# Turned maxima in the bank of their projection, and another order of the attention cycle

### What does this kernel compute?

```python
x = x + attn(layernorm(x), Wq, Wk, Wv, Wo)                      # self-attention, causal, rotary q and k
x = x + xattn(layernorm(x), ctx, Wq, bq, Wk, bk, Wv, bv, Wo, bo)  # cross-attention, no mask
x = x + ffn(layernorm(x), weight, weight_scale)                 # fp8-quantised linear layer
# x: (8, 256, 1024) f32; 32 query heads of 32, 8 key/value heads
scores = einsum(q, k) / sqrt(32);  attn = softmax(scores);  out = einsum(attn, v)
```

### Which lines change?

The maxima of a unit are turned into the bank that its query projection has left (the last unit's into bank 0 of the heads), and negated from there. A projection that takes such a bank waits for the negation, and so does the output projection for bank 0. The offsets of both stages change, and scores now stand behind the turn in a slot. The cycle on TensorE is now: maxima, values of the unit ahead, three projection slots, turn, scores, five projection slots. The order in which ScalarE and VectorE test for their steps in a slot is as it was.

```diff
--- before.py
+++ after.py
@@ -107,10 +107,10 @@
         self.slots = self.out[-1] + 1
 
 
-TIMES = [Offsets(high=9, low=10, maxes=12, turn=20, scores=24, pv=28, den=0, refine=2, high2=4, low2=7, out_from=4, out_step=3,
-                 second=lambda out: [85 + i for i in range(7)]),
-         Offsets(high=8, low=9, maxes=12, turn=19, scores=24, pv=28, den=0, refine=1, high2=4, low2=6, out_from=4, out_step=3,
-                 second=lambda out: [85 + i for i in range(6)])]
+TIMES = [Offsets(high=9, low=10, maxes=12, turn=15, scores=23, pv=29, den=1, refine=2, high2=4, low2=5, out_from=4, out_step=3,
+                 second=lambda out: [84 + i for i in range(7)]),
+         Offsets(high=8, low=9, maxes=12, turn=15, scores=23, pv=29, den=1, refine=2, high2=3, low2=4, out_from=4, out_step=3,
+                 second=lambda out: [84 + i for i in range(6)])]
 V_AT = [SLOT, 2 * SLOT]
 CONST_DMAS = 3
 CONSTS = 11
@@ -217,6 +217,10 @@
         by_block_of_heads = heads[:, :, :].rearrange("p g (b s) -> p g b s", s=S)
         obank = [acc[i][:, 0:T] for i in OUT_BANKS]
         dbank = [acc[i][:, T:2 * T] for i in OUT_BANKS]
+
+        def turned_bank(attn, u):
+
+            return bank(f"Q{attn}.{u}")[:, 0:T] if u < UNITS - 1 else heads[:, 0, 0:T]
 
         rope_in = sem("rope_in")
         const_in = sem("const_in")
@@ -721,7 +725,7 @@
                         dve.wait_ge(maxes_turned, n + 1)
 
                         at_least(dve, score_full, n - 1)
-                        nc.vector.tensor_scalar(mneg[n % 2][:, :], obank[n % 2], -1.0, None, ALU.mult).then_inc(neg_done, 1)
+                        nc.vector.tensor_scalar(mneg[n % 2][:, :], turned_bank(attn, k[0]), -1.0, None, ALU.mult).then_inc(neg_done, 1)
                     if (k := slot_task(sl, at.maxes)) is not None:
                         n = unit_of(attn, k[0])
 
@@ -841,6 +845,9 @@
 
                 w = weights(name, P) if k == 0 else [kt_view(h, P) for h in place(CHUNK[name])]
                 dst = take_bank(name) if k == 0 else bank(name)
+                if k == 0 and name[0] == "Q" and int(name[3:]) >= 2:
+
+                    pe.wait_ge(neg_done, unit_of(int(name[1]), int(name[3:]) - 1))
                 high, last = product(dst[:, 0:T], [h[:, k, :] for h in w], [h[:, k, :] for h in of_t],
                                      k == 0, k == KT - 1)
                 if k == 0:
@@ -867,6 +874,9 @@
                 for half in halves:
                     use = f"{name}.{2 * tt + half}"
                     dst = take_bank(use) if k == 0 else bank(use)
+                    if k == 0 and name[0] == "O" and tt == 0 and half == 0:
+
+                        pe.wait_ge(neg_done, unit_of(int(name[1]), UNITS - 1))
                     if k == 0 and name[0] == "O" and tt == 1 and half == 0:
 
                         pe.wait_ge(exp_done, unit_of(int(name[1]), UNITS) * 2)
@@ -919,17 +929,14 @@
                 n = unit_of(attn, u)
                 pe.wait_ge(max_out, (n + 1) * 2)
 
-                at_least(pe, on_lo, n - 1)
-                if u < 2:
-                    wait_drained(pe, f"V{attn}.{u}")
                 for tt in range(TT):
-                    last = nc.tensor.transpose(obank[n % 2][:, tt * P:(tt + 1) * P], mx[n % 2][:, tt, :], ident[:, :])
+                    last = nc.tensor.transpose(turned_bank(attn, u)[:, tt * P:(tt + 1) * P], mx[n % 2][:, tt, :], ident[:, :])
                 last.then_inc(maxes_turned, 1)
 
             def scores(attn, u):
 
                 causal, n, t = attn == 0, unit_of(attn, u), TILE[f"Q{attn}.{u}"]
-                pe.wait_ge(neg_done, n + 1)
+                pe.wait_ge(neg_done, n + 1 + (u == UNITS - 2))
 
                 pe.wait_ge(max_out, (n + 1 + (u < UNITS - 1)) * 2)
                 q = part[t % PARTS]
@@ -963,6 +970,10 @@
                 pe.wait_ge(exp_done, (n + 1) * 2)
 
                 at_least(pe, on_lo, n - 1)
+                if u == 0:
+
+                    for tt in range(TT):
+                        wait_drained(pe, f"V{attn}.{tt}")
                 column_groups(attn, n, obank[n % 2], lambda kt: v_sb[:, kt, HD * u:HD * (u + 1)])
                 column_groups(attn, n, dbank[n % 2], lambda kt: ones[:, :]).then_inc(pv_done, 1)
 
@@ -971,8 +982,6 @@
                 for sl in range(at.slots):
                     if (k := slot_task(sl, at.pv)) is not None:
                         pv_and_sums(attn, k[0])
-                    if (k := slot_task(sl, at.scores)) is not None:
-                        scores(attn, k[0])
                     if (k := slot_task(sl, 0, SLOT)) is not None:
                         project(f"Q{attn}.{k[0]}", k[1], ht)
                     if attn == 0 and sl + 1 in V_AT:
@@ -988,6 +997,8 @@
                         output_step(f"O{attn}", on, 1, at.second.index(sl))
                     if (k := slot_task(sl, at.turn)) is not None:
                         transpose_maxima(attn, k[0])
+                    if (k := slot_task(sl, at.scores)) is not None:
+                        scores(attn, k[0])
                     if sl in KEYS_AT[attn]:
                         copied_keys(KEYS_AT[attn][sl])
                     if (k := slot_task(sl, at.maxes)) is not None:
```

### What does the profiler show before the change?

One profiled execution on the slowest core, in us unless ns is written; L12 is line 12 of the kernel. 1 busy time (PEld: TensorE's weight loads), 2 busy tenths in 40 slices (PEclk: granted clock), 3 DMA queues, 4 the chain that ended last, 5 costly groups with the idle time before them and its releaser, 6 DMA issues.

```text
span 309.4 us, 6226 instructions; the slowest of 8 cores (302.8 to 309.4 us)
## 1 busy us (share of the span) xinstructions
PE 255.0 (82%) x2651; PEld 206.2 (67%) x2651; DVE 150.1 (49%) x288; ACT 112.5 (36%) x178; POOL 150.6 (49%) x81
## 2 busy tenths in 40 slices
PE   3799998889787789999898775866839799829995
PEld 3699896767675567789897555555525568627774
DVE  2916464654665342238555425334342322799731
ACT  1463413336524624113572555245342461201000
POOL 4577640365956323033479833633577494526120
PEclk9969999999999799999999999799787999968999
DMA  7994455210121100389643012050070004000012
GB/s 191 322 312 160 138 169 173 70 50 23 68 70 21 51 0 3 57 144 372 265 138 139 22 48 70 0 205 3 0 264 10 3 0 138 0 0 0 2 41 95
DMA packets 9119, 29.66 MB, mean 96 GB/s; under 512 B 1146, under 2 KB 1540, under 8 KB 9092
## 3 DMA queue, kind: packets, MB, share of 16 engines
q1 hardware_dynamic: 8496, 28.22, 28.6%
q10 hardware_dynamic: 596, 1.05, 0.9%
HBM read 28.22 MB, written 1.05 MB: 95 GB/s over the span
## 4 chain that ended last, share of the span: by engine, by line
PE 57%; DVE 23%; ACT 9%; issue 6%; DMA 2%; POOL 1%; SPq 0%; DVEq 0%; ACTq 0%
DVE mx L732 9%; PE acc L957 8%; PE acc L803 7%; PE heads L943 7%; PE acc L805 6%; PE acc L804 6%; PE heads L909 5%; ACT probs_a L503 3%; PE heads L803 3%; PE heads L804 3%; PE heads L805 2%; ACT probs_b L503 2%; DMA xres<-in_x 2%; DVE stats L581 2%; DVE xres L665 2%
## 5 line engine op out<-in xcount | busy, mean ns | idle before, releaser
L329 POOL TENSOR_TENSOR w_lo<-w_raw,w_hi 128x1024 fp32r<-128x1024 f32 x44 | 104.9, 2395 | 117.6 <-ACT w_hi L463 117.5
L732 DVE TENSOR_REDUCE mx<-heads 128x4 f32<-128x1024 f32 (+1 forms) x32 | 33.4, 1087 | 37.4 <-PE heads L909 26.1
L463 ACT ACTIVATE w_hi<-w_raw 128x1024 fp32r<-128x1024 f32 x44 | 45.8, 1054 | 12.4 <-DMA w_raw<-in_chunks 11.9
L803 PE MATMUL acc<-ht_hi,w_hi 128*128 128x256 f32 x144 | 44.8, 311 | 1.1 <-POOL w_lo L329 1.1
L804 PE MATMUL acc<-ht_hi,w_lo 128*128 128x256 f32 x144 | 41.0, 284 | 0.0
L805 PE MATMUL acc<-ht_lo,w_hi 128*128 128x256 f32 x144 | 40.8, 283 | 0.0
L803 PEld LDWEIGHTS acc<-ht_hi,w_hi 128*128 128x128 f32 x144 | 27.6, 192 | 7.1 <-issue 5.3
L943 PE MATMUL heads<-part,keys 32*128 32x256 f32 (+1 forms) x384 | 18.3, 295 | 15.4 <-DVE mx L732 15.4
L503 ACT ACTIVATE probs_a<-heads 128x1024 f32<-128x1024 f32 (+1 forms) x16 | 13.8, 915 | 41.7 <-PE heads L948 23.8
L804 PEld LDWEIGHTS acc<-ht_hi,w_lo 128*128 128x128 f32 x144 | 27.8, 193 | 0.2
L805 PEld LDWEIGHTS acc<-ht_lo,w_hi 128*128 128x128 f32 x144 | 27.7, 193 | 0.0
(11 more groups left out here) (188 smaller groups left out, 506.7 us busy)
## 6 DMA issues: line engine op xcount, KB each, us to landing
w_raw<-in_chunks SPq DMA_DIRECT2D x44, 512.0 KB, 4.8
xres<-in_x SPq DMA_DIRECT2D x4, 256.0 KB, 4.6
c_raw_lo<-in_ctx SPq DMA_DIRECT2D x2, 512.0 KB, 5.9
out_x<-xres ACTq DMA_DIRECT2D x4, 256.0 KB, 2.1
bo_sb<-in_bo SPq DMA_DIRECT2D x1, 512.0 KB, 9.9
c_raw_hi<-in_chunks SPq DMA_DIRECT2D x1, 512.0 KB, 5.3
c_raw_lo<-in_chunks SPq DMA_DIRECT2D x1, 512.0 KB, 7.1
h_raw_hi<-in_chunks SPq DMA_DIRECT2D x1, 512.0 KB, 4.9
```

The source lines that it names most:

```text
L329: tensor_tensor(lo, raw_place(c), hi.bitcast(FP32), ALU.subtract).then_inc(lo_split[PLACE[c]], 1)
L463: return nc.scalar.activation(dst, src, ACT.Copy)
L732: nc.vector.reduce_max(mx[n % 2][:, qt, :].rearrange("p (g d) -> p g d", d=HD)[:, :, 0], by_block_of_heads[:, :, qt, 0:nk], AX.X).then_inc ...
L803: high = nc.tensor.matmul(dst, left[0], right[0], start=first, stop=False)
```

### How long did it take before?

| | |
|---|---|
| median of 3 runs | 311.89 us |
| profiled execution | 311.23 us |
| its span, slowest core | 309.4 us (all cores 302.8 to 309.4) |
| mean granted clock, cores | 0.950 to 0.966 |
| TensorE busy | 255.0 us (82%) |
| VectorE, ScalarE, GpSimd busy | 150.1, 112.5, 150.6 us |

### What was expected?

The prediction took TensorE's fixed order to bound the kernel, a unit lasting its matmuls plus its stops. Its terms, 311.9 - 12 - 3 + 1 + 0 to 2, gave about 299 us, range 292 to 306.

### Did it help?

Change in run time: -4.1%.

The kernel with the change takes 299.34 us (median; runs from 299.18 to 302.1) against 312.3 us before, run beside it: ratio 0.9592, 95% interval 0.956 to 0.9625. The ratio leaves out one slow run of either kernel (302.1 us, and 323.53 us of the kernel before). The profiled execution took 299.18 us, the span of its slowest core is 297.4 us (all cores 292.7 to 297.4).

The account below looks back on a forecast made before the run.

Parts of the forecast that it names:

- both old waits: On TensorE: the 15.4 us waiting for maxima should go, and the 15.3 us for the output's low part goes.
- the maxima would then wait for their query tile: Cross-attention: the tile's chain ends 4.14 us after scores began, against 1.15 and 1.9 us of TensorE work; stop about 1.0 us.
- The unit of cross-attention: Cross-attention on TensorE: a unit should go from 11.2 to about 8.8 us, one new stop replacing 3.38 us of two.
- The gain of cross-attention: Cross-attention: of about 21 us of waits some 9 stay, 12 us saved, 2 to 4 us more with fewer slow stretches.
- The slow values: Slow stretches on TensorE, values taking 3.3 to 3.9 us instead of 1.9; 2 to 4 us saved if fewer.
- Self-attention was called even or 1 us worse: Self-attention units: a new stop of some 1.8 us equals the present ones together; no gain, perhaps 1 us lost.
- its scenario for the other side: Self-attention's single stop lowers the clock, the tail loses several us, cross-attention stays bound by ScalarE's chain: 312 us or little more.
- the sum: Whole kernel: 311.9 - 12 - 3 + 1 + 0 to 2 gives about 299 us.
- The end of each stage: End of both stages: about 1 us lost, since the seventh unit's scores wait for the last negation.
- The stop in self-attention: Self-attention: with a weight split before the query tile, its low part ends at 5.56 us against 3.8 us work; stop 1.8 us.

### Why was the prediction right, and where it missed?

The change makes the kernel 4.1% faster (312.3 to 299.34 us, ratio interval 0.956 to 0.9625), as forecast: about 299 us. The main cause is in cross-attention. TensorE there stood still twice in each unit, 2.02 us ahead of the turn, for the low part of an earlier unit's output, because the turn used that output's bank, and 1.36 us ahead of the scores, for the reduced maxima. After the change it stands still once, for 1.04 us, and a unit takes 8.51 us at full clock for 11.22, or for 12.75 where the clock had fallen. With cross-attention alone changed the kernel took 295.62 us against 311.13 us; with self-attention alone changed it took 313.5 us.

- That both old waits would go from the steady units: right. The waits for the reduced maxima fell from 15.4 to 3.3 us, those of the turn for the output's low part from 15.3 us to none.
- That the maxima would then wait for their query tile, split only behind the exponentials on ScalarE, for about 1.0 us: right, 1.04 us. With the tile's high part ahead of the exponentials the stop was 0.21 us and the kernel took 290.98 us against 311.13.
- The unit of cross-attention, put at 8.8 us: 8.51 us. I had counted TensorE's work about 0.3 us too high: busy time went from 7.84 us in a unit at full clock to 7.47 us. Why it fell was not looked into.
- The gain of cross-attention, put at 12 us by the waits and 2 to 4 us more for the clock: with that stage alone changed, 15.9 us (11.7 to 20.1). The five intervals between its first six scores, mean of the eight cores, went from 57.4 to 42.6 us. Of this 3.2 us is the clock: before, 16 of 32 of these units had a slow stretch (12.75 to 12.9 us for 11.22), after none had. The slow values had been read as 3.3 to 3.9 us; from their start to the next matmul they take 2.5 to 3.6 us.
- Self-attention was called even or 1 us worse for its stop, put at 1.8 us. The stop was 1.55 us and a unit at full clock 0.47 us shorter than before, so its steady units gained. The stage lost all the same: with it alone changed the kernel was 2.4 us slower, ratio 1.0036 at the least. The lower clock in steady units, which the prediction had only in its scenario for the other side, is not the reason: in that kernel 2 of 32 such units were slowed, and the five intervals took 49.4 us for 51.5. It does come with the whole change, where 11 of 32 such units took 11.5 us and the intervals took 51.1 us.
- What the sum left out is the filling of the two stages. With three slots alone between the first maxima and their turn, TensorE waits for the reduction there, and a projection waits for a negation. From the first maxima to the first scores it is 13.2 us for 11.5 in self-attention and 11.1 us for 7.8 in cross-attention.
- The end of each stage was put at about 1 us lost, since the scores of the seventh unit wait for the last negation. That wait is there, 0.52 us in either stage. The larger one was not named: the first output projection needs the bank of the last query tile and waits 2.64 us in self-attention and 2.15 us in cross-attention for that tile's low part. The last two intervals between scores became 2.2 us longer in self-attention (19.2 to 21.4 us), where the sixth ran at a granted clock of 0.77 (core 0). In cross-attention they became 3.8 us shorter (22.5 to 18.7), where an old stop of 3.65 us gave way to the one of 2.15 us.
- The stop in self-attention was laid to the weight split between the exponentials and the query tile: right. With the later splits one slot further on, the stop was 0.61 us, the unit 9.07 us, and the kernel took 292.26 us against 300.1 us for the whole change on the same chip.

So the mechanism of the gain was right, and that the sum met 299 us so closely is in part luck: the 5 us lost in filling were not in it, and against them stand the 3.8 us gained at the end of cross-attention, where a loss had been forecast. Why self-attention loses was mostly missed: not by the stop in its units, but by its filling and its end.

How the gain is divided within the change: with the new bank and the new place of turn and scores, but the values back before the maxima, the kernel took 300.67 us against 311.13 us (0.9576 to 0.9772), a unit of cross-attention 9.62 us. So turning the maxima early, into a bank that nobody else waits for, makes the larger part of a cross-attention unit's gain (11.22 to 9.62 us), and the values between maxima and turn the rest (to 8.51 us). In self-attention the values' new place cost time: its seven intervals between scores took 67.8 us with the values back and 72.5 us with the whole change, and for the whole kernel the intervals of the two ratios overlap. The place of the scores was not tried by itself. The bank and the slot of the turn were not tried one without the other, and by the programs they cannot be. With the old bank, the negation stands ahead of the low part of the same output bank in VectorE's program, and the turn would wait for that low part forever. With the new bank and the old slot of the turn (19 or 20), the projection that takes the bank at slot 16 would wait for a negation that stands behind it.

### What carries over to other kernels?

In a pipeline where every engine has one fixed order, price a new order by the chain that it brings next to the bottleneck, not by the waits that it takes away: the new stop here could be read beforehand from one unit of the old timeline (start of the scores to the end of the query tile's low part, less TensorE's work in between). Price the filling and the end of the pipeline by themselves: here filling the two stages took 5 us more, and that was in no term. A result that nobody needs for a while should not be parked in a buffer whose next release ends a long chain. Before shortening or lengthening stops on TensorE, look at the granted clock of each unit: here units with one stop of 1.48 to 1.55 us were slowed in 25 of 128 cases, and units with two short ones of nearly the same sum (0.56 and 0.95 us) in none.

### What did the runs show of the hardware that was not expected?

- One stop of 1.48 to 1.55 us in a unit of 10.0 us came with a granted clock of 0.85 in some units, where two stops of 0.56 and 0.95 us in 10.47 us had left it at 1.00. Over the eight cores of every kernel with that stop, 25 of 128 such units took 11.5 us (11 and 7 of 32 with the whole change, 2 with self-attention alone, 5 with the query tile ahead of the exponentials). Of the kernels without it none of 128 did, the stop of 0.61 us (units of 9.07 us) included. What decides which of the units with the stop are slowed is open.
- The low stretches begin while TensorE is at work: on core 0 after the change, a stop of 1.48 us ends at 61.58, and the values at 63.29 take 1.25 and 1.52 us for 0.86 and 0.83 us elsewhere. So a slow stretch of 1.5 us a unit is paid behind the stop, not in it.
- In cross-attention before the change, with stops of 1.36 and 2.02 us in a unit, every second unit on the profiled core had a clock of 0.87 (12.75 us), the others 1.00 (11.22 us); over the eight cores 16 of 32 were slowed. With one stop of 1.04 us, all five units from 172.26 to 214.83 take 8.5 us at 1.00, and none was slowed on any core of the kernels that have this stage changed.
- At the end of cross-attention a stop of 2.15 us comes with a clock of 0.86 in its interval, which takes 11.7 to 12.0 us on all eight cores; with the query tile ahead of the exponentials the stop is about 0.2 us, and the interval takes 8.6 us on all eight (clock 1.00 on core 7).
- In the last slices of the span after the change the granted clock is lower (a row of 8) than before. From the last scores to the end, the mean of the eight cores is 63.2 us for 61.2 before. In a second trace of the same kernel it is 61.1 us, with a clock of 0.92 from there on (core 0) for 0.86 in the first. So the change does not bring these 2 us with it.
